# Order of the steps in the quantised feed-forward: x's product ahead of the hidden tile's, the wide tile's maximum last

### What is the reference?

```python
def act_quant_fake(x):
    scale = 127.0 / jnp.clip(jnp.max(jnp.abs(x), axis=-1, keepdims=True), 1e-05)
    return jnp.clip(jnp.round(x * scale), -128.0, 127.0) / scale
...
def bitlinear(x, w, b):
    dqx = act_quant_fake(x)
    dqw = weight_quant_fake(w)
    return jnp.einsum('btd,hd->bth', dqx, dqw) + b
h = layernorm(x, ln1_g, ln1_b)      # 128 channels
h = bitlinear(h, w1, b1)            # 128 -> 512
h = jax.nn.gelu(h, approximate=False)
h = layernorm(h, ln2_g, ln2_b)      # 512 channels
h = bitlinear(h, w2, b2)            # 512 -> 128
return h
```

### What does the change do?

On VectorE centring the hidden tile comes ahead of the statistics of x, the maximum and rounding of x come ahead of the wait for the shifted hidden tile, and the hidden tile's maximum comes last. On GpSimd the layer norm of x comes ahead of the shift. ScalarE and PE take x's conversion, transposition and product ahead of those of the hidden tile. As the bias no longer stands behind the hidden tile's transposition by way of PE, it gets a wait of its own on the conversion that reads the tile it overwrites.

```diff
 def bias(m, p):                                   # VectorE
+    if has(m, -2):
+        dve.wait_ge(s.low_b, m - 1)
     for t in range(NT):
         dve.wait_ge(s.hidden_full, NT * m + t + 1)
...
     gather_hidden(n, p)
+    centre_hidden(n, p)
     gather_x()
-    centre_hidden(n, p)
     centre_x()
     if has(n, 1):
         bias(n + 1, 1 - p)
     scale_x()
+    peak_x()
+    guard_x()
     if has(n, -1):
         final(n - 1, 1 - p)
-    peak_x()
-    dve.wait_ge(s.shift_h, NT * (n + 1))
-    for step in (peak_h, guard_x, guard_h, reciprocal_x, reciprocal_h, level_x, level_h):
-        step()
+    reciprocal_x()
+    level_x()
     if nxx:
         round_x(n + 2, p)
+    dve.wait_ge(s.shift_h, NT * (n + 1))
+    for step in (peak_h, guard_h, reciprocal_h, level_h):
+        step()
...
+    if has(n, 2):                                 # GpSimd
+        ln_pool(pool, s, g, 0, n + 2, twice=True)
     for t in range(NT):
         pool.wait_ge(s.scaled_h, NT * n + t + 1)
         pool.tensor_tensor(out=hid[p][:, t, :], in0=hid[p][:, t, :], in1=cfg.shift2,
                            op=ALU.add).then_inc(s.shift_h, 1)
-    if has(n, 2):
-        ln_pool(pool, s, g, 0, n + 2, twice=True)
...
     if has(n, 1):                                 # ScalarE
         gelu(n + 1, 1 - p)
+    if has(n, 2):
+        integers_x(n + 2, p)
+        transposed_x(n + 2)
     act.wait_ge(s.rounded_b, NT * (n + 1))
     act.activation(ints_b, hid[p], ACT.Identity, bias=g.minus_round[:, :]).then_inc(s.low_b, 1)
-    if has(n, 2):
-        integers_x(n + 2, p)
     act.wait_ge(s.bt_full, n + 1)
     act.activation(intsT[p][:, :, :], BT[:, :].bitcast(BF16).rearrange("p (n q) -> p n q", n=HT),
                    ACT.Copy).then_inc(s.bt_ready, 1)
-    if has(n, 2):
-        transposed_x(n + 2)
...
 def body(n, p):                                   # PE
+    if has(n, 2):
+        transposed_x(n + 2)
+        hidden(n + 2, p)
     pe.wait_ge(s.low_b, n + 1)
...
     last.then_inc(s.bt_full, 1)
-    if has(n, 2):
-        transposed_x(n + 2)
     pe.wait_ge(s.bt_ready, n + 1)
...
     last.then_inc(s.out_full, 1)
-    if has(n, 2):
-        hidden(n + 2, p)
```

### What did one profiled run look like?

How to read it: one execution, slowest core, us unless ns; L and a number is a source line. 1 busy time by engine, 2 the same in 40 slices (tenths; PEclk the granted TensorE clock), 3 DMA queues, 4 the chain that set the end, 5 groups by cost and what they waited for, 6 DMA issues and landing times. The chain is left out here.

```text
span 2680.7 us, 52921 instructions
## 1 busy us (share of the span) xinstructions
PE 1979.7 (74%) x17188; PEld 1291.8 (48%) x17188; DVE 1676.9 (63%) x4320; ACT 941.6 (35%) x1961; POOL 1005.6 (38%) x1781
## 2 busy tenths in 40 slices
PE   3888867739998677777757889887676222699856
PEld 1555544436665344444446566676443111466632
DVE  2666657754445566566523799637676766588659
ACT  0343323322221344444433444440232333355421
POOL 3334321020000377777853344462210445344310
PEclk9999978859999799999979799998788555699959
DMA  4000000000000010001000000000000000000000
GB/s 125 2 0 0 1 1 1 0 0 1 0 0 28 1 26 19 18 18 26 19 18 2 11 0 0 1 0 31 1 0 0 0 0 0 1 1 0 1 4 28
DMA packets 23690, 25.94 MB, mean 10 GB/s; under 512 B 4704, under 2 KB 19488, under 8 KB 23456
## 3 DMA queue, kind: packets, MB, share of 16 engines
q1 hardware_dynamic: 23584, 24.58, 3.6%
HBM read 13.04 MB, written 2.10 MB: 6 GB/s over the span
## 5 line engine op out<-in xcount | busy, mean ns | idle before, releaser
L980 DVE TENSOR_REDUCE negmax<-bank 128x2 f32<-128x512 f32 x256 | 164.4, 685 | 98.2 <-PE bank L1207 97.9
L1916 POOL TENSOR_TENSOR E<-E,recips 128x512 f32<-128x512 f32 x128 | 134.0, 1047 | 236.9 <-DVE recips L1875 236.7
L1068 POOL TENSOR_TENSOR prob<-prob 128x256 f32<-128x256 f32 x256 | 180.2, 739 | 0.0
L378 POOL TENSOR_SCALAR_AFFINE_SELECT prob<-prob 128x256 f32<-128x256 f32 x256 | 99.8, 408 | 205.9 <-ACT prob L419 205.9
L1128 ACT ACTIVATE prob<-bank 128x512 f32<-128x512 f32 x256 | 132.2, 602 | 118.0 <-PE bank L1230 118.0
L306 DVE TENSOR_REDUCE negmax<-bank 128x2 f32<-128x512 f32 (+1 forms) x192 | 123.7, 686 | 74.7 <-PE bank L480 74.7
L2059 PE MATMUL bank<-KX,xT 128*128 128x512 f32 x256 | 146.7, 658 | 19.7 <-ACT KX L1970 15.6
L160 POOL TENSOR_SCALAR veps<-mv 128x2 f32<-128x2 f32 x160 | 35.6, 222 | 322.2 <-DVE mv L191 319.7
L419 ACT ACTIVATE prob<-bank 128x384 f32<-128x384 f32 x256 | 106.3, 496 | 140.6 <-PE bank L506 140.6
L1062 POOL TENSOR_SCALAR_AFFINE_SELECT prob<-prob 128x256 f32<-128x256 f32 x256 | 99.2, 416 | 126.0 <-ACT prob L1128 121.8
L162 POOL TENSOR_TENSOR rstd<-veps,minus_half 128x2 f32<-128x2 f32 x192 | 137.3, 715 | 16.0
(11 more groups left out here) (345 smaller groups left out, 5272.1 us busy)
## 6 DMA issues: line engine op xcount, KB each, us to landing
shared<-recips SPq DMA_DIRECT2D x64, 128.0 KB, 3.2
out_x<-X SPq DMA_DIRECT2D x16, 128.0 KB, 1.8
row_tile<-in_rows SPq DMA_DIRECT2D x1, 1792.0 KB, 13.7
weights_first<-in_L_w SPq DMA_DIRECT2D x3, 512.0 KB, 5.7
sums<-Oraw SPq DMA_DIRECT2D x64, 16.0 KB, 1.7
ctxT<-in_ctxT SPq DMA_DIRECT2D x2, 256.0 KB, 9.3
weights_first<-in_L_w SPq DMA_DIRECT2D x2, 256.0 KB, 4.7
weights_second<-in_L_w SPq DMA_DIRECT2D x2, 256.0 KB, 3.2
```

Source lines behind the costliest of these rows:

```text
L378: pool.affine_select(out=b[:, 0:3:2, :], in_=b[:, 0:3:2, :], compare_op=ALU.is_ge, fill=0.0, base=0, pattern=[[0, 2], [1, P]], channel_mul ...
L980: dve.tensor_reduce(negmax[:, qt, :].rearrange("p (g j) -> p g j", g=G)[:, g0:g0 + 2, 2 * jp + odd], two_groups(bank), AX_X, ALU.max, nega ...
L1068: pool.tensor_tensor(out=exps[:, 0:T], in0=exps[:, 0:T], in1=exps[:, T:2 * T], op=ALU.add).then_inc(s.summed, 1)
L1916: pool.tensor_tensor(out=by_head(E[u]), in0=by_head(E[u]), in1=recips[u][:, :].unsqueeze(2).to_broadcast([P, HU, TC]), op=ALU.mult).then_i ...
```

### How fast was the old version?

| what | value |
|---|---|
| median of 3 runs | 2684.54 us (2682.8 to 2686.41) |
| profiled execution, its own time | 2682.75 us |
| profiled execution, span of the trace | 2680.7 us |
| VectorE (DVE) busy over the span | 1676.9 us (63%) |
| TensorE (PE) busy over the span | 1979.7 us (74%) |
| GpSimd (POOL) / ScalarE (ACT) busy | 1005.6 / 941.6 us |
| the stage that the diff touches, first to last start of the conversion of the hidden levels (line 2727) | 2102.1 to 2295.5 us |

### What was predicted before the run?

VectorE (10.5 us) and the loop through the hidden tile (10.42 us) together bound a body at 10.7 us; 2.7 us saved in 13 bodies, 35 us, plus about 1 us gives 2684.5 - 36 = 2648.5 us, between 2640 and 2662.

### What happened to the run time?

The kernel needs nearly the same time, 0.22% less.

| what | before | after |
|---|---|---|
| median | 2683.39 us (20 runs, 2678.32 to 2691.12) | 2677.9 us (20 runs, 2668.15 to 2684.73) |
| ratio | | 0.9978, 95% interval 0.9969 to 0.9987 |
| profiled execution, own time / span | 2682.75 / 2680.7 us | 2671.98 / 2670.2 us |
| VectorE busy | 1676.9 us | 1711.3 us |
| stage: first statistics of x to the end of the last final step | 223.9 us | 212.2 us |

The kernel is faster by 5.5 us at the medians, not by 36. Within the stage itself the trace shows 11.7 us less. VectorE is busy 34.4 us longer, although no instruction was added to it.

What follows compares the result with a forecast made beforehand.

Steps and rivals of the forecast that it cites:

- The waits that were to go: VectorE's idle 1.87 us before the bias and 1.60 us before scaling x, 48.4 us over the stage, both taken away.
- No arithmetic is added, so VectorE's own work stays 9.90 us, plus 0.6 us of gaps: VectorE in one body: 13.37 - 1.87 - 1.60 = 9.90 us, plus some 0.6 us where dependent steps stand closer.
- the estimate of 10.5 us for VectorE: VectorE's floor per body after the change: 9.90 us of work plus some 0.6 us of new gaps.
- VectorE stretches GpSimd's power and shift: Way to the slower side (chance of slower 0.07): GpSimd's steps before the maximum grow over 3 us a body, near 2690 us.
- The loop through the hidden tile as a second floor of 10.42 us: Per body: 8.62 us from level_b to the shift's end, plus 1.80 us from the maximum to the next level_b.
- 13 bodies times the saving of one: Over the stage: 2.7 us saved in each of 13 full bodies, 35 us, and about 1 us at the ends.
- The forecast 2.7 us a body: Saving claimed per full body, which was to fall from 13.37 to 10.7 us.

Runs made afterwards that it cites:

- the second trace: The changed kernel run again unaltered: 2679.45 us (2671.35 to 2683.55, 10 runs), ratio 0.9967 to the kernel before; its stage took 212.3 us.

### Why was the prediction wrong?

**The waits that were to go did go: right.** In a body, the work on one batch, VectorE had waited 1.87 us for x's first product ahead of the bias, and 1.60 us for GpSimd's power ahead of the x scaling, 48.4 us in the stage. After the change both are 0.0.

**"No arithmetic is added, so VectorE's own work stays 9.90 us, plus 0.6 us of gaps": this is the step that failed.** A body was to last 10.7 us and lasted 12.40 (13.37 before). The sum took each instruction's length from a trace in which it ran at another time, beside other work. The x scaling (a scalar_tensor_tensor with both tensors in SBUF) used to run after GpSimd's shift, the addition of a row to the hidden tile. The change brings it beside the shift, and there it is held until the shift ends: the pair lasts 2.18 us instead of 0.61, 1.57 of the 1.70 us by which the body was missed, about 20 us over 13 bodies. That is the main cause.

With the row that it adds read from PSUM and nothing else altered, the pair lasted 0.59 us beside the same shift, the stage fell from 212.2 to 198.1 us and the kernel from 2678 or 2679 to 2659.5 us. Behind it stood a second hold: x's guard (it keeps x's maximum from being zero), a tensor_scalar on two numbers a partition, then met the shift and took 0.85 us instead of 0.17. With the final step of the batch before, which reads PSUM, put ahead of the guard too, the body was 11.00 us, the stage 193.3 us and the kernel took 2649.7 us. That this is close to the forecast 2648.5 is partly luck: the stage gave 30.6 of the 36 us forecast, and the stages behind happened to take 376.4 us instead of 380.2. A third hold was in every kernel with the new order: centring the hidden tile met GpSimd's addition of a row to the residual and took 906 ns on the mean instead of 754. In the body of 11.00 us it cost 0.48 us and the guard 0.29; without the two the body would be 10.23 us by this sum. So the estimate of 10.5 us for VectorE, gaps included, was sound for a VectorE that is not held.

The Trainium skill, page "SBUF — State Buffer", section "Who interferes with whom", states this rule: a VectorE instruction with two SBUF inputs contends with a GpSimd instruction that reads SBUF, while one with at most one SBUF input, outside the two-port modes, does not. The traces agree: 2.18 us with two SBUF tensors and 0.59 us with one beside the shift, and the bias, with one tensor in PSUM, at 0.74 us beside the shift and 0.75 us ahead of it. The same section says that tensor_scalar can enter a mode that uses the shared ports; the guard's 0.85 us fits, but no run here shows the mode itself.

**"VectorE stretches GpSimd's power and shift", the way named to the other side: the wrong victim.** The shift hardly changed (2.49 to 2.54 us), nor did the power for x (0.71 and 0.70 us). It was VectorE that was held, and VectorE has no slack in a full body. Two of GpSimd's small steps for the hidden tile did get slower (0.54 us for an addition that took 0.23, 1.07 us for a power that took 0.71 us in one body before and 1.27 in the next); as the maximum still came well after the shift, that cost nothing visible.

**The loop through the hidden tile as a second floor of 10.42 us: not reached in a full body.** The loop runs from the hidden tile's levels by rounding, conversion, transposition, scaling and shift to its next maximum. After the change that maximum starts 2.35 us after the shift's end, and still 0.98 us after it in the body of 11.00 us. Only ahead of the last two maxima, with no x left to prepare, does VectorE wait for the shift (1.47 and 1.46 us); they follow after 10.03 and 10.02 us, so the loop took some 0.4 us less than forecast there.

**13 bodies times the saving of one: right as a method.** The bodies before last 13.37 and 13.29 us in turn, 12.40 after: 0.93 us less each on the mean, some 12 us in all, and the stage became 11.7 us shorter (11.6 in the second trace). The forecast 2.7 us a body was the part that was off.

**From 11.7 us in the stage to 5.5 us at the medians: only partly explained.** The stages behind took 381.8 us in both traces of the changed kernel, and 380.2 and 376.5 us in two of the kernel before, so between 1.6 and 5.3 us were given back there; that would leave 6.4 to 10.1 us, and the interval of the ratio allows 3.5 to 8.3. In seven traces 376.4 and 376.5 us go with a granted TensorE clock of 0.72 in the first 40 us behind the stage, 380.2 to 382.0 us with 0.63. Whether the clock there is due to the change, to the moment at which the stage happens to end or to the chip is open. The stages ahead, which are the same code, took from 2075.5 to 2086.1 us in seven traces, so a difference of a few microseconds between medians is not to be read as coming from this stage alone.

### What carries over to other kernels?

When a change lets two engines run at the same time that took turns before, the lengths in the old trace are not the lengths in the new one: for every VectorE step that moves, look up what GpSimd does at its new place, and whether the step reads two tensors from SBUF. The guard, a tensor_scalar with one, was held as well, so the small steps are to be looked up too. A wait in front of such a step may be what keeps it out of the collision: GpSimd's part of this change alone, with the wait ahead of the bias left in, made the stage 205.5 us, against 212.2 us for the whole. Where the order can't be altered, one operand in PSUM can take the step out of the way: here the stage went from 212.2 to 198.1 us.

### What did the runs show of the hardware that had not been expected?

- Beside GpSimd's shift the hold lasts to the shift's end, and short instructions suffer most: a 0.35 us scaling becomes 0.91 or 1.35 us, ending 0.15 us after the GpSimd instruction beside which it stood, and a guard on two numbers becomes 0.85 us, ending 0.02 us after it.
- Not held beside GpSimd's shift: the bias and the final step (one tensor in PSUM, 1.40 and 0.60 us for two), x's maximum (0.42 us), the x scaling with its row in PSUM (0.59 us).
- Centring the hidden tile was held beside GpSimd's addition to the residual (1.86 us for two instead of 1.39). It goes the other way too: an addition on two numbers that GpSimd did beside the centring took 0.54 us instead of 0.23.
- VectorE's busy time counts the hold: 1711.3 us after, 1676.9 before, with the same work. The x scalings are 20.3 us of the difference and the centring 4.6 us.
